# B of group 0's first two blocks in a buffer of its own, and a new order at the hand-over from the tiles to the groups

## The chip, the cores and the metric

The kernel runs on one core of one Trainium2 chip. Its time is the device time of one execution in microseconds (us); kernels are compared by the median of several runs. The trace is one profiled execution, with times counted from the start of its span. The engines are TensorE (PE; its weight loads are a track of their own, PEld), VectorE (DVE), ScalarE (ACT), GpSimd (POOL) and SyncE (SP). DMA is issued here by SP, ACT and POOL.

## The reference, cut to what matters

```
x = x + L0_ffn(L0_cond(x, weight, itok_B_3_7), ...)      # x: [128, 32, 512]
x = x + L1_ffn(L1_cond(x, ..., itok_B_2_6, 0), ...)

def L1_cond(x, ...):                                     # one of 16 LoRA sets for each sequence
    gate = x @ W_gate.T + 0.5 * (x @ A_gate[i].T) @ B_gate[i].T      # 512 -> 1376
    up   = x @ W_up.T   + 0.5 * (x @ A_up[i].T)   @ B_up[i].T
    act  = silu(gate) * up
    return act @ W_down.T + 0.5 * (act @ A_down[i].T) @ B_down[i].T  # 1376 -> 512
```

L0 is linear in x. The kernel folds it into one 512x512 matrix for each of eight adapters; L1_ffn, linear but for a softmax over four experts, is joined with W_down into one table w2. A float32 product is made of three products of a high and a low part, so each weight and each activation is split into `hi` (copied by ACT) and `lo` (subtracted by DVE).

## The kernel before, in words

The program runs through three stages. First it builds the joined tables, sorts the sequences and makes the adapter matrices `c_hi`, `c_lo`. Then it applies them to **tiles** of four sequences (128 rows): SP loads `xs` (line 545, four DMAs a tile, three buffers), ACT and DVE split it into `xh` and `xl`, PE multiplies (lines 638 to 640), DVE evacuates `x1o` (`evac_x1`, line 1462) and ACT stores it to memory (`store_x1`, line 1036). Beside the first tiles GpSimd loads the four rows of w_up (`stage`, line 1715, each when an earlier tile or stage is done), then the A tables of group 0 (`agu`, line 1718, eight DMAs), then after tile 12 the first three blocks of w_gate (`wg_first`, line 1720), and after the stores of 16 tiles the first group's rows (`xo`, line 1727).

Last come 16 **groups** of eight sequences (256 columns). A group runs over 11 blocks f of the 1376 channels (block 0 has 96 channels, the others 128). For each block PE does `base(g, f)` (line 800: 24 matmuls, the half of w_up and the half of w_gate), then `lora_b(g, f)` (line 838: B times t, into the same bank), then `down(g, f - 2)` (line 863). ACT makes b_hi, the silu, the hi part of A-down and of the activation; DVE makes b_x, the product, and the lo parts. t, the product of A and x, comes out of the end of base(g, 0); DVE masks it (`t_f`, line 1549), ACT copies it (t_hi, t_x) and DVE subtracts (t_x). In group 0, ACT and DVE also split the w2 rows and four pieces of w_gate in each of the first blocks (split_wg(3 + f) at the end of block f, for f from 0 to 3). Only the first group loads and splits these; the tables over which `wg_hi`, `w2`, `bst` (B) and `ad` (A-down) lie hold the adapter matrices until the last tile is done, and so the loads of bst and ad wait for `wg_hi_ready`.

All engines run hand-written programs in order, and wait on semaphores. At the hand-over from the last tile to group 0 the order is this:

- SP, on the first `wg_hi_ready`: half of `bst[0]` (four DMAs of 92 KB, line 433), then the w2 rows 0 and 1 once three blocks of w_gate are split (line 585), then `ad` (eight DMAs, line 464), then `bst[1]`.
- POOL, on the first `wg_hi_ready`: the other half of `bst[0]` (line 1732), then the four pieces `wg_raw` of w_gate, 512 KB each (line 1735).
- ACT: wg blocks 0 and 1, `store_x1` of the last tile, wg block 2, b_hi of block 0, t.
- DVE: wg blocks 0 and 1, `evac_x1` of the last tile, the mask, b_x of block 0, wg block 2, t.

`bst[0]` holds B for blocks 0 to 5, so b_hi of block 0 waits for all eight of its loads.

Of the kernel before, what the change touches and what calls it, by code (L numbers as in the profile page):

```python
# [32 lines left out]
P = 128  # L33
NB, SEQ, D = 128, 32, 512
NA, NE, R40 = 8, 3, 40
# [103 lines left out]
def adaln_ffn_program(nc, d, out):  # L139
    ctx = ExitStack()  # L140
    with ctx:
# [3 lines left out]
        def dram(name, shape):  # L145
# [18 lines left out]
        adapter_at = Z.place("adapter_at", [1, NA], I32)  # L164

        counts = Z.place("counts", [1, 8], I32)
# [92 lines left out]
        xo0 = T2.place("xo0", [P, 2, D], F32)  # L259

# [57 lines left out]
        first_agu_loaded, first_x1_loaded, first_b_loaded = (  # L318
            sem(n) for n in ("first_agu_loaded", "first_x1_loaded", "first_b_loaded"))
# [91 lines left out]
        def _(sp):  # L411
# [161 lines left out]
            load_b(0, slots, 0, range(SPT))  # L573
# [15 lines left out]
            load_ad_whole(slots)  # L589
# [359 lines left out]
        def _(act):  # L949
# [176 lines left out]
            def split_b(g, par, f):  # L1126
                h, k = int(f >= FH[0]), (par + f) % 2
                if f == 0:
                    if isinstance(g, int) and g == 0:
                        act.wait_ge(first_b_loaded, 16 * SPT)  # L1130
                    act.wait_ge(bst_loaded[0], 16 * GB * g + 16 * SPT)
                elif f == FH[0]:
                    act.wait_ge(bst_loaded[1], 16 * GB * (g + 1))
                wait(act, gu_done, g * FB + f - 1)
                c0 = FO[f] - FO[h * FH[0]]
                copy(b_hi[k][:, :, 0:FW[f]], bst[h][:, :, c0:c0 + FW[f]]).then_inc(b_hi_ready, 1)
# [16 lines left out]
            split_wg(1)  # L1153
            store_x1(last_tile + 1, 1)
            split_wg(2)
            split_b(0, 0, 0)
            split_t(0)

# [74 lines left out]
        def _(dve):  # L1233
# [325 lines left out]
            def split_b(g, par, f):  # L1559
                h, k = int(f >= FH[0]), (par + f) % 2  # L1560
                c0 = FO[f] - FO[h * FH[0]]
                dve.wait_ge(b_hi_ready, g * FB + f + 1)
                dve.scalar_tensor_tensor(b_x[k][:, :, 0:FW[f]], b_hi[k][:, :, 0:FW[f]].bitcast(F32), b_sign[:, bass.ds(g, 1)],  # L1563
                                         bst[h][:, :, c0:c0 + FW[f]], ALU.mult, ALU.add).then_inc(b_x_ready, 1)
# [11 lines left out]
            evac_x1(last_tile + 1, 1, last_tile * 8)  # L1576
            set_mask(0)
            split_b(0, 0, 0)
            split_wg(2)
            split_t(0, 0)  # L1580
# [122 lines left out]
        def _(pool):  # L1703
# [12 lines left out]
            pool.wait_ge(order_ready, 7)  # L1716
            for j, lora in enumerate(of_first(lora_slot, NC2)):
                pool.dma_start(agu[:, j, :], d["a_gu"][lora]).then_inc(first_agu_loaded, 16)
            pool.wait_ge(tile_done, 2 * KC + 4)
# [9 lines left out]
            loras = of_first(lora_slot, NC2)  # L1729
            pool.wait_ge(wg_hi_ready, 1)  # L1730
            for j in range(SPT, GB):
# [63 lines left out]
```

## Time and profile before

| | |
|---|---|
| median of 3 runs | 1121.86 us (1120.6 to 1123.93) |
| the profiled execution | 1124.46 us, of which its span is 1122.8 us |
| PE busy | 1087.5 us, 97% of the span |
| DVE, ACT, POOL busy | 552.6 us, 454.7 us, 16.6 us |
| granted TensorE clock, mean | 0.986 of full speed |
| DMA | 109.05 MB; 97 GB/s in the mean |

The page cuts the span into 40 slices of 28 us. The tiles lie in the fifth to the eighth slice, the hand-over at the end of the eighth, the first blocks of group 0 in the ninth, and everything after is more blocks and groups of the same kind, with PE busy in nine tenths or more of every slice but the last. PE, which is nearly always busy, sets the time; what is to be read is where it stands still or runs at the lower clock. A row of a timeline gives the start, the duration, the engine, the line, the operation with its output and inputs, and in brackets how long the engine was idle before it and what ended that. The DMA-issuing instructions of SP and ACT are in rows of their queues (SPq, ACTq).

### The profile page before, as it was taken

Reading aid. Unit: us, or ns where it says so; the run is one execution under the profiler, and the core shown is the slowest. Engines: PE = TensorE matmul, PEld = TensorE weight load, DVE = VectorE, ACT = ScalarE, POOL = GpSimd, SP = SyncE. Lnnn points to the kernel's source line nnn. Section 1 sums busy time; section 2 is a strip of 40 time slices with the busy share of each in tenths; the row PEclk is TensorE's granted clock in tenths of the full one; section 3 lists DMA queues with packets and bytes.
Section 4 is the critical chain, followed back from the end, with each engine's and each line's share of the span. In section 5 each row is a group of like instructions: output and inputs, shape, how many; then the busy total and the mean of one; then the engine's idle time right before and its main releaser. Section 6 shows DMA issues by size and latency. Waiting matters only on the chain.

```text
span 1122.8 us, 26344 instructions
## 1 busy us (share of the span) xinstructions
PE 1087.5 (97%) x7998; PEld 1047.5 (93%) x7999; DVE 552.6 (49%) x1600; ACT 454.7 (40%) x1266; POOL 16.6 (1%) x33
## 2 busy tenths in 40 slices
PE   6999999959999999999999999999999999999996
PEld 6788778859999999999999999999999999999996
DVE  4556554455645453545454535354536354545443
ACT  4243332344444443534353525353535344434342
POOL 0000011000000000000000000000000000000000
PEclk9899999979999999999999999999999999999998
DMA  8342576473332222322232323222332233232301
GB/s 295 142 137 66 157 246 217 142 209 105 81 86 72 78 73 73 80 73 79 61 88 67 83 62 84 69 77 65 81 75 71 69 82 78 74 76 75 79 25 29
DMA packets 116563, 109.05 MB, mean 97 GB/s; under 512 B 51490, under 2 KB 87586, under 8 KB 115518
## 3 DMA queue, kind: packets, MB, share of 16 engines
q1 hardware_dynamic: 107502, 87.19, 28.6%
q10 hardware_dynamic: 6928, 12.76, 3.1%
q0 software_dynamic: 1984, 7.06, 2.3%
q8 instruction: 100, 1.64, 0.6%
q14 instruction: 49, 0.40, 0.1%
HBM read 86.05 MB, written 20.88 MB: 95 GB/s over the span
## 4 chain that ended last, share of the span: by engine, by line
PE 91%; DMA 3%; SPq 3%; issue 1%; ACT 1%; DVE 1%; DVEq 0%; ACTq 0%
PE bank L800 44%; PE bank L863 25%; PE bank L638 4%; PE bank L639 4%; PE bank L640 4%; PE bank L838 4%; DMA bdn<-in_b_down 1%; PE bank L756 1%; SPq L545 1%; PE bank L897 1%; PE bank L898 1%; DMA xs<-in_x 1%; PE bank L880 1%; DMA bst<-in_b_gu 0%; DMA ad<-in_a_down 0%
## 5 line engine op out<-in xcount | busy, mean ns | idle before, releaser
L1669 DVE TENSOR_TENSOR sg<-sg,bank 128x256 f32<-128x256 f32 (+1 forms) x176 | 73.6, 418 | 263.6 <-ACT sg L1197 263.6
L800 PE MATMUL bank<-xt_hi,wu_hi 128*128 128x256 f32 x704 | 200.2, 284 | 0.0
L800 PE MATMUL bank<-xt_hi,wu_lo 128*128 128x256 f32 x704 | 199.9, 284 | 0.0
L800 PE MATMUL bank<-xt_lo,wu_hi 128*128 128x256 f32 x704 | 199.8, 284 | 0.0
L800 PE MATMUL bank<-xt_hi,wg_hi 128*128 128x256 f32 x704 | 198.8, 282 | 0.2 <-DVE wg_lo L1243 0.2
L800 PE MATMUL bank<-xt_hi,wg_lo 128*128 128x256 f32 x704 | 198.8, 282 | 0.0
L800 PE MATMUL bank<-xt_lo,wg_hi 128*128 128x256 f32 x704 | 198.6, 282 | 0.0
L1197 ACT ACTIVATE sg<-bank 128x256 f32<-128x256 f32 (+1 forms) x176 | 67.3, 382 | 311.9 <-PE bank L838 311.9
L863 PE MATMUL bank<-w_hi,act_hi 128*128 128x274 f32 (+1 forms) x704 | 158.3, 306 | 0.0
L863 PE MATMUL bank<-w_hi,act_lo 128*128 128x274 f32 (+1 forms) x704 | 152.2, 298 | 0.0
L863 PE MATMUL bank<-w_lo,act_hi 128*128 128x274 f32 (+1 forms) x704 | 151.8, 297 | 0.0
L800 PEld LDWEIGHTS bank<-xt_hi,wu_hi 128*128 128x128 f32 x704 | 135.7, 193 | 0.3 <-DVE sg L1669 0.2
L800 PEld LDWEIGHTS bank<-xt_lo,wu_hi 128*128 128x128 f32 x704 | 135.7, 193 | 0.0
L800 PEld LDWEIGHTS bank<-xt_hi,wu_lo 128*128 128x128 f32 x704 | 135.6, 193 | 0.0
L800 PEld LDWEIGHTS bank<-xt_hi,wg_hi 128*128 128x128 f32 x704 | 134.2, 191 | 0.3 <-ACT wg_hi L951 0.3
L800 PEld LDWEIGHTS bank<-xt_lo,wg_hi 128*128 128x128 f32 x704 | 133.9, 190 | 0.0
L800 PEld LDWEIGHTS bank<-xt_hi,wg_lo 128*128 128x128 f32 x704 | 133.9, 190 | 0.0
L863 PEld LDWEIGHTS bank<-w_hi,act_hi 128*128 128x128 f32 (+1 forms) x704 | 113.7, 191 | 1.2
L863 PEld LDWEIGHTS bank<-w_lo,act_hi 128*128 128x128 f32 (+1 forms) x704 | 114.8, 190 | 0.0
L863 PEld LDWEIGHTS bank<-w_hi,act_lo 128*128 128x128 f32 (+1 forms) x704 | 114.4, 190 | 0.0
L951 ACT ACTIVATE act_hi<-sg 128x256 fp32r<-128x256 f32 (+1 forms) x176 | 73.5, 418 | 70.9 <-DVE sg L1669 70.9
L1563 DVE SCALAR_TENSOR_TENSOR b_x<-b_hi,b_sign,bst 128x256 fp32r<-128x256 f32 (+1 forms) x176 | 83.5, 475 | 27.0 <-ACT b_hi L951 25.9
(232 smaller groups left out, 1604.4 us busy)
## 6 DMA issues: line engine op xcount, KB each, us to landing
bst<-in_b_gu SPq DMA_DIRECT2D x124, 92.0 KB, 2.9
bst<-in_b_gu SPq DMA_DIRECT2D x128, 80.0 KB, 2.6
xs<-in_x SPq DMA_DIRECT2D x136, 64.0 KB, 2.1
x_sorted<-x1o ACTq DMA_DIRECT2D x34, 256.0 KB, 2.5
out<-xo SPq DMA_DIRECT2D x124, 64.0 KB, 1.6
xo<-x_sorted SPq DMA_DIRECT2D x120, 64.0 KB, 1.8
agu<-in_a_gu SPq DMA_DIRECT2D x120, 64.0 KB, 1.9
ad<-in_a_down SPq DMA_DIRECT2D x120, 48.0 KB, 1.8
```

Source lines behind the costliest of these rows:

```text
L545: sp.dma_start(xs[k][:, j, :, :], d["x"][b]).then_inc(xs_loaded[k], 16)
L638: pe.matmul(dst, lhs[0], rhs[0], start=start, stop=False)
L639: pe.matmul(dst, lhs[0], rhs[1], start=False, stop=False)
L640: return pe.matmul(dst, lhs[1], rhs[0], start=False, stop=stop)
L756: last = pe.transpose(m_bank[u][:, c * P:(c + 1) * P], xo[par][:, u, c * P:(c + 1) * P], ident[:, :])
L800: return pe.matmul(dst[:, q * GT:(q + 1) * GT], w[k][:, c, cols], (xt_hi, xt_lo)[m][:, c, :], start=(at == 0), stop=False, skip_group_chec ...
L838: last = pe.matmul(dst[0:FW[f], q * GT:(q + 1) * GT], b[0:rows, q, 0:FW[f]], t[0:rows, q, :], start=False, stop=(q == 1 and n == len(terms ...
L863: last = pe.matmul(bank[2 * u + h][:, a:b], lhs, table[0:w, f, c0 + a:c0 + b], start=(f == 0 and table is w2_hi and lhs is a_hi), stop=(f ...
L951: return act.activation(dst, src, ACT.Copy)
L1197: act.activation(sg[k][0:FW[f], :], gu_bank[k][0:FW[f], 0:GT], ACT.Silu).then_inc(silu_done, 1)
L1563: dve.scalar_tensor_tensor(b_x[k][:, :, 0:FW[f]], b_hi[k][:, :, 0:FW[f]].bitcast(F32), b_sign[:, bass.ds(g, 1)], bst[h][:, :, c0:c0 + FW[f ...
L1669: dve.tensor_tensor(s, s, gu_bank[k][0:FW[f], GT:2 * GT], ALU.mult).then_inc(mul_done, 1)
```

## The change

B of blocks 0 and 1 (224 columns of each of eight adapters, 28 KB each) gets a buffer `b_first` that overlies nothing which is in use during the tiles, and GpSimd loads it after the first group's rows. To make room, two small tables move under the mask. The rest of `bst[0]`, columns 224 to 736 (64 KB for each adapter), is loaded by GpSimd, all eight of them; SP loads none of it, and loads `ad` first on `wg_hi_ready`, ahead of the w2 rows. ACT and DVE take b_hi, b_x and t of block 0 ahead of w_gate's third block and of the last tile's evacuation and store. GpSimd's `agu` now waits for tile 12, and `wg_first` for tile 16.

ACT, from the second block of w_gate on. Before:

```order
L951 ACTIVATE wg_hi<-wg_first 128x4x128 [waits wg_first_loaded]
L1036 ISA [waits x1_ready]
L1036 DMA x_sorted<-x1o_131 128x512
L951 ACTIVATE wg_hi<-wg_first 128x4x128 [waits wg_first_loaded]
L951 ACTIVATE b_hi_139<-bst_155 128x2x96 [waits bst_loaded0,first_b_loaded]
...
L951 ACTIVATE t_hi<-t_f 32x512 [waits t_f_ready]
L951 ACTIVATE t_x<-t_f 32x512 x2
...
L951 ACTIVATE b_hi_140<-bst_155 128x256
```

and now:

```order
L950 ACTIVATE wg_hi<-wg_first 128x4x128 [waits wg_first_loaded]
L950 ACTIVATE b_hi_140<-b_first 128x2x96 [waits first_b_loaded]
L950 ACTIVATE wg_hi<-wg_first 128x4x128 [waits wg_first_loaded]
...
L950 ACTIVATE t_hi<-t_f 32x512 [waits t_f_ready]
L950 ACTIVATE t_x<-t_f 32x512 x2
...
L1035 ISA [waits x1_ready]
L1035 DMA x_sorted<-x1o_131 128x512
L950 ACTIVATE b_hi_141<-b_first 128x256
```

b_hi of block 0 reads b_first and stands ahead of the third w_gate block; the store of the last tile, with its wait for DVE, now stands between t and b_hi of block 1.

DVE at the same place (x1o_131 is the last tile's evacuation). Before:

```order
L1462 TENSOR_TENSOR x1o_131<-bank,bias_132 128x512 [waits x1_stored1,tile_done]
L1536 TENSOR_TENSOR mask<-key_at,key_slot 128x256
L1563 SCALAR_TENSOR_TENSOR b_x_141<-b_hi_139,b_sign,bst_155 128x2x96 [waits b_hi_ready]
L1243 TENSOR_TENSOR wg_lo<-wg_first,wg_hi 128x4x128 [waits wg_hi_ready]
...
L1549 SCALAR_TENSOR_TENSOR t_f<-mask,bank 32x512 [waits mask_ready,lora_a_done]
L1243 TENSOR_TENSOR t_x<-t_f,t_hi 32x512 [waits t_hi_ready]
```

and now:

```order
L1537 TENSOR_TENSOR mask<-key_at,key_slot 128x256
L1565 SCALAR_TENSOR_TENSOR b_x_142<-b_hi_140,b_sign,b_first 128x2x96 [waits b_hi_ready]
...
L1550 SCALAR_TENSOR_TENSOR t_f<-mask,bank 32x512 [waits mask_ready,lora_a_done]
L1244 TENSOR_TENSOR t_x<-t_f,t_hi 32x512 [waits t_hi_ready]
...
L1244 TENSOR_TENSOR wg_lo<-wg_first,wg_hi 128x4x128 [waits wg_hi_ready]
L1461 REGISTER_ALU
L1463 TENSOR_TENSOR x1o_131<-bank,bias_132 128x512 [waits x1_stored1,tile_done]
```

The evacuation and the third w_gate block moved behind t.

GpSimd after the first group's rows, up to its last instruction. Before (the row of bst_155 stands four times):

```order
L1732 ISA [waits wg_hi_ready]
L1732 DMA bst_155<-in_b_gu 16x2x736
...
L1735 DMA wg_raw<-in_w_gate 128x4x256 x4
```

and now (the rows of b_first and of bst_156 stand eight times each):

```order
L1734 DMA b_first<-in_b_gu 16x2x224
...
L1737 ISA [waits wg_hi_ready]
L1737 DMA bst_156<-in_b_gu 16x2x512
...
L1741 DMA wg_raw<-in_w_gate 128x4x256 x4
```

Between the wait and the first piece of wg_raw there are eight DMAs where there were four.

The diff, without the declarations:

```diff
@@ SP @@
             sp.wait_ge(wg_hi_ready, 1)
-            load_b(0, slots, 0, range(SPT))
+            load_ad_whole(slots)
...
             load_w2(0)
             load_w2(1)
-            load_ad_whole(slots)
             load_b(0, slots, 1)
@@ ACT, split_b @@
-                if f == 0:
-                    if isinstance(g, int) and g == 0:
-                        act.wait_ge(first_b_loaded, 16 * SPT)
-                    act.wait_ge(bst_loaded[0], 16 * GB * g + 16 * SPT)
+                first = isinstance(g, int) and g == 0
+                if first and f in (0, 2):
+                    act.wait_ge((first_b_loaded, first_bst_loaded)[f // 2], 16 * GB)
+                elif f == 0:
+                    act.wait_ge(bst_loaded[0], 16 * GB * g)
...
-                copy(b_hi[k][:, :, 0:FW[f]], bst[h][:, :, c0:c0 + FW[f]]).then_inc(b_hi_ready, 1)
+                src = b_first if first and f < 2 else bst[h]
+                copy(b_hi[k][:, :, 0:FW[f]], src[:, :, c0:c0 + FW[f]]).then_inc(b_hi_ready, 1)
@@ ACT, hand-over @@
             split_wg(1)
+            split_b(0, 0, 0)
+            split_wg(2)
+            split_t(0)
             store_x1(last_tile + 1, 1)
-            split_wg(2)
-            split_b(0, 0, 0)
-            split_t(0)
@@ DVE, hand-over @@
             split_wg(1)
-            evac_x1(last_tile + 1, 1, last_tile * 8)
             set_mask(0)
             split_b(0, 0, 0)
+            split_t(0, 0)
             split_wg(2)
-            split_t(0, 0)
+            evac_x1(last_tile + 1, 1, last_tile * 8)
@@ POOL @@
             pool.wait_ge(order_ready, 7)
+            pool.wait_ge(tile_done, 2 * KC + 4)
             for j, lora in enumerate(of_first(lora_slot, NC2)):
                 pool.dma_start(agu[:, j, :], d["a_gu"][lora]).then_inc(first_agu_loaded, 16)
-            pool.wait_ge(tile_done, 2 * KC + 4)
+            pool.wait_ge(tile_done, N_EARLY)
             pool.dma_start(wg_first[:, :, :], d["w_gate"][:, :, 0:WGC]).then_inc(wg_first_loaded, 16)
...
             loras = of_first(lora_slot, NC2)
+            for j in range(GB):
+                pool.dma_start(b_first[j * R:(j + 1) * R, :, :], d["b_gu"][loras[j]][:, :, 0:FO[2]]).then_inc(first_b_loaded, 16)
             pool.wait_ge(wg_hi_ready, 1)
-            for j in range(SPT, GB):
-                pool.dma_start(bst[0][j * R:(j + 1) * R, :, :], d["b_gu"][loras[j]][:, :, 0:FHC[0]]).then_inc(first_b_loaded, 16)
+            for j in range(GB):
+                pool.dma_start(bst[0][j * R:(j + 1) * R, :, FO[2]:FHC[0]], d["b_gu"][loras[j]][:, :, FO[2]:FHC[0]])\
+                    .then_inc(first_bst_loaded, 16)
```

(2 * KC + 4 is 12, N_EARLY is 16, GB is 8, SPT is 4, FO[2] is 224, FHC[0] is 736.)

## Rows read from the trace of the kernel before

**Rows 1.** Timeline of PE, group 0, blocks 0 to 5

```profile
223.00 0.28 PE L800 MATMUL bank<-xt_hi,wg_lo 128*128 128x256 f32 x1
...
233.15 0.71 PE L838 MATMUL bank<-t_x,b_x 96*96 96x256 f32 x2 [6.98 <-ACT t_x L951]
...
234.78 0.58 PE L800 MATMUL bank<-xt_hi,wu_hi 128*128 128x256 f32 x1
...
243.56 0.77 PE L838 MATMUL bank<-t_x,b_x 96*128 96x256 f32 x2 [4.37 <-DVE b_x L1563]
...
250.29 0.40 PE L838 MATMUL bank<-t_x,b_x 96*128 96x256 f32 x2
...
259.75 0.40 PE L838 MATMUL bank<-t_x,b_x 96*128 96x256 f32 x2
```

**Rows 2.** Timeline of ACT, the hand-over and block 0

```profile
223.28 0.63 ACT L951 ACTIVATE wg_hi<-wg_first 128x512 fp32r<-128x512 f32 x1 [1.88 <-DVE x1o L1462]
228.81 0.36 ACT L951 ACTIVATE b_hi<-bst 128x192 fp32r<-128x192 f32 x1 [4.89 <-DMA bst<-in_b_gu]
...
232.92 0.42 ACT L951 ACTIVATE b_hi<-bst 128x256 fp32r<-128x256 f32 x1
...
239.55 0.40 ACT L951 ACTIVATE w_hi<-ad 128x64 fp32r<-128x64 f32 x2 [5.28 <-DMA ad<-in_a_down]
...
240.72 1.04 ACT L951 ACTIVATE wg_hi<-wg_raw 128x1024 fp32r<-128x1024 f32 x1
```

**Rows 3.** Timeline of DVE, the hand-over

```profile
222.04 0.68 DVE L1462 TENSOR_TENSOR x1o<-bank,bias 128x512 f32<-128x512 f32 x1
...
230.25 0.69 DVE L1549 SCALAR_TENSOR_TENSOR t_f<-mask,bank 32x512 f32<-32x512 f32 x1
231.64 0.69 DVE L1243 TENSOR_TENSOR t_x<-t_f,t_hi 32x512 fp32r<-32x512 f32 x1 [0.69 <-ACT t_hi L951]
```

**Rows 4.** Timeline of POOL, its DMA issues

```profile
143.33 1.71 POOL L1718 DMA_DIRECT2D agu<-in_a_gu  x3 [1.15 <-issue]
...
149.59 0.54 POOL L1718 DMA_DIRECT2D agu<-in_a_gu  x1 [2.61 <-issue]
153.96 0.54 POOL L1718 DMA_DIRECT2D agu<-in_a_gu  x1 [3.84 <-issue]
...
221.31 1.15 POOL L1732 DMA_DIRECT2D bst<-in_b_gu  x2 [41.84 <-ACT wg_hi L951]
...
224.08 0.80 POOL L1735 DMA_DIRECT2D wg_raw<-in_w_gate  x1 [0.28 <-issue]
...
242.41 0.75 POOL L1735 DMA_DIRECT2D wg_raw<-in_w_gate  x1 [5.56 <-issue]
```

**Rows 5.** Timeline of SP's queue, the loads of A-down

```profile
231.35 4.08 SPq L464 DMA_DIRECT2D ad<-in_a_down  x8
```

**Rows 6.** DMA issues: how many, KB each, median us to landing; whole span

```profile
wg_raw<-in_w_gate POOLq DMA_DIRECT2D x4, 512.0 KB, 5.7
```

**Rows 7.** DMA issues of 242 to 243 us, the fourth piece alone

```profile
wg_raw<-in_w_gate POOLq DMA_DIRECT2D x1, 512.0 KB, 4.1
```

**Rows 8.** Timeline of PE, the tile that starts late

```profile
151.46 0.49 PE L638 MATMUL bank<-c_hi,xh 128*128 x1 [2.76 <-DVE xl L1243]
```

**Rows 9.** Chain that ended last, start and us, before that tile

```profile
142.63 7.31 DMA xs<-in_x
```

**Rows 10.** DMA issues of 130 to 136 us, the third row of w_up

```profile
stage<-in_w_up POOLq DMA_DIRECT2D x1, 688.0 KB, 4.9
```

**Rows 11.** DMA issues of 142 to 148 us, the fourth row of w_up

```profile
stage<-in_w_up POOLq DMA_DIRECT2D x1, 688.0 KB, 7.6
```

**Rows 12.** Windows: busy of PE, PEld, DVE, ACT, POOL, granted clock, DMA share, GB/s

```profile
142.00:148.00 6.00, 6.00 (x28) 4.87 (x27) 3.69 (x7) 2.21 (x4) 3.41 (x7) 1.00 0.97 277
152.30:155.80 3.50, 3.50 (x10) 2.72 (x9) 2.62 (x4) 1.47 (x2) 0.54 (x1) 0.51 0.59 185
243.50:247.90 4.40, 4.34 (x19) 4.38 (x20) 3.85 (x10) 2.98 (x8) 0.00 (x0) 0.50 0.81 249
```

More of the change, by code:

```diff
@@ L163, in adaln_ffn_program @@
         mask_down = Z.place("mask_down", [P, 2, DR], F32)
-        adapter_at = Z.place("adapter_at", [1, NA], I32)
-        counts = Z.place("counts", [1, 8], I32)
+        adapter_at = before.place("adapter_at", [1, NA], I32)
+        counts = before.place("counts", [1, 8], I32)
         N_USED, N_PAIRS, LAST_TILE, N_STORED, N_SPLIT = range(5)
@@ L259, in adaln_ffn_program @@
         xo0 = T2.place("xo0", [P, 2, D], F32)
+        b_first = T2.place("b_first", [P, 2, FO[2]], F32)
         t_f = Region(nc, Y.at, top).place("t_f", [P, 2, GT], F32)
@@ L317, in adaln_ffn_program @@
         wg_hi_ready, wg_lo_ready, wu_tail_ready = sem("wg_hi_ready"), sem("wg_lo_ready"), sem("wu_tail_ready")
-        first_agu_loaded, first_x1_loaded, first_b_loaded = (
-            sem(n) for n in ("first_agu_loaded", "first_x1_loaded", "first_b_loaded"))
+        first_agu_loaded, first_x1_loaded, first_b_loaded, first_bst_loaded = (
+            sem(n) for n in ("first_agu_loaded", "first_x1_loaded", "first_b_loaded", "first_bst_loaded"))
         w2_loaded = [sem(f"w2_loaded{k}") for k in range(2)]
@@ L1562, in split_b @@
                 dve.wait_ge(b_hi_ready, g * FB + f + 1)
+                src = b_first if isinstance(g, int) and g == 0 and f < 2 else bst[h]
                 dve.scalar_tensor_tensor(b_x[k][:, :, 0:FW[f]], b_hi[k][:, :, 0:FW[f]].bitcast(F32), b_sign[:, bass.ds(g, 1)],
-                                         bst[h][:, :, c0:c0 + FW[f]], ALU.mult, ALU.add).then_inc(b_x_ready, 1)
+                                         src[:, :, c0:c0 + FW[f]], ALU.mult, ALU.add).then_inc(b_x_ready, 1)
             def split_ad(g, f):
```

## The prediction

> **What bounds the kernel now.** I began with the page's slices: PE is the bound nearly everywhere, and its slices fall short at the tiles and at the hand-over to group 0. The change touches those two places alone, so I read the chain of waits there and then each engine's timeline, PE first.
>
> At the hand-over PE ends its second base at 233.15 - 6.98 = 226.17 us and then stands still for 6.98 us; lora_b of block 0 starts at 233.15, and lora_b of block 2 comes after a second stop of 4.37 us, at 243.56 [rows 1]. The first stop goes back to B: ACT waited 4.89 us for bst, took b_hi of block 0 only at 228.81, and t stands behind that in the order of ACT and DVE, although what t needs, the end of base(0, 0), was there at 223.3 [rows 1, 2]. The second stop goes back to A-down: ACT waited 5.28 us for ad, until 239.55, and behind that stand the w_gate piece (240.72) and b_hi of block 2 [rows 2]. After each stop PE runs some microseconds at the lower of its two levels, 1.2 GHz instead of 2.4 (0.50 granted from 243.5 to 247.9) [rows 12]. From block 3 on PE has no stop: lora_b of block 3 and of block 5 start at 250.29 and 259.75, that is two blocks in 9.46, or 4.73 us a block [rows 1]. What comes after 259.75 is the same in both kernels, so **the start of lora_b of block 5 is the mark** against which I count.
>
> At the tiles PE waited 2.76 us at 151.46 [rows 8]. The chain goes there through an xs load that took 7.31 us [rows 9], while the DMA engines were 97% busy at 277 GB/s [rows 12]. After that stop PE again ran at half clock, 0.51 from 152.3 to 155.8 [rows 12].
>
> **The change part by part, the hand-over.** *B early.* b_first is loaded right after the first group's rows, long before its use, so ACT's wait of 4.89 is gone, and t is bound by the end of base(0, 0) at 223.28. From t_f to lora_b it took 233.15 - 230.25 = 2.9 us [rows 1, 3]. The t_f of the new kernel starts at 223.4, which gives lora_b(0, 0) at 226.3: right behind base(0, 1), and the first stop is gone.
>
> *What now stands on the way to block 1.* DVE's third w_gate block and the evacuation (0.68 us each) now come after t_x, which ends 231.64 + 0.69 - 230.25 = 2.1 after t_f [rows 3]: 223.4 + 2.1 + 1.4 = 226.9. ACT's store waits for that; before, ACT's next work began 223.28 - 222.72 = 0.56 after the evacuation's end [rows 2, 3]. So b_hi of block 1 starts at 227.4, and base(0, 2) 234.78 - 232.92 = 1.86 later [rows 1, 2], at 229.3 against 234.78: a new stop of some 2 us on PE, in place of 7. At full clock this base takes 24 matmuls, some 2.9 us, and ends at 232.2.
>
> *A-down first.* Before, 239.55 - 231.35 = 8.2 us went by from the first issue to the use [rows 2, 5]. SP is now released together with POOL, at about 221.3 [rows 4]: A-down is there at 229.5 or sooner. Nothing waits for it there for more than a microsecond. The w2 rows 0 and 1, behind it on SP's queue, wait as before for the third w_gate block, now ready at 226.2, which is past SP's last A-down issue (221.3 + 4.1).
>
> *What is late next: wg_raw.* At the end of block 0, ACT splits the first piece of w_gate, and b_hi of block 2 stands behind it. POOL issues four more DMAs ahead of that piece. They cost (224.08 - 221.31) / 4 = 0.69 us each [rows 4], so the piece goes out at 224.08 + 2.8 = 226.85 and lands 5.7 later [rows 6], at 232.55. From the split's start to lora_b of block 2 it took 243.56 - 240.72 = 2.84 [rows 1, 2]: now 235.4, and PE has stood still for 3 us. In the order of POOL the fourth piece left (242.41 - 224.08) = 18.33 us after the first [rows 4]: now at 245.2. It landed in 4.1 [rows 7], at 249.3, and lora_b of block 5 follows at 249.3 + 2.84 = **252.1**. PE's own work allows 235.4 + (259.75 - 243.56) = 251.6 [rows 1], with the slow stretch behind its stop as before; so PE and the pieces arrive nearly together. Gain: 259.75 - 252.1 = **7.6 us**. Ends: with 5.7 for the last piece 253.7, a gain of 6.0; if the pieces are no bound and the clock stays high (block 2 to 3 in 4.73 instead of 6.73), 249.6, a gain of 10.1.
>
> **The tiles.** Six of the eight agu loads went out behind the fourth row of w_up [rows 4], 6 x 64 KB in a stretch that was full at 277 GB/s: 1.4 us of the DMA engines' time [rows 12]. They now go after tile 12, at some 160 us. The bounds: nothing, if the xs load was late by the row of w_up alone; or the whole, 2.76 of waiting and the slow stretch behind it, whose 3.5 us at half clock hold what takes 1.75 at full clock, together 4.5. For the whole speaks that the third row of w_up landed in 4.9 and the fourth, with agu beside it, in 7.6 [rows 10, 11]. I take the middle way: 1.4 us of traffic less, the wait falls to 1.4, and after so short a stop the clock does not fall (1.75): **3.1 us**. wg_first after tile 16 and the eight b_first loads I cost at nothing: PE has the tiles' work beside them, and they are wanted only at the hand-over. If that cover fails, it costs a stop like the one at 151.46, 4.5 us.
>
> **The sum.** 7.6 + 3.1 = 10.7 us. Against the profiled execution's own 1124.46 that is 1113.8; that execution lies 2.6 above the median, and what it had extra the trace does not say. From the median, 1121.86 - 10.7 = **1111 us**.
>
> **The rivals.** *The early stop stays.* The xs load is held by the row of w_up, and agu takes only its share. For it: 688 KB of w_up in the same queue came first. Then of the 4.5 us only 0 to 1.4 come back, 1121.86 - 7.6 - 0.7 = 1113.6. The Trainium skill, "DMA: Bandwidth & Descriptors", section "Queues, rings and completion order", says that each DMA engine takes its queues in turn, a packet from each; by that rule a load in GpSimd's queue slows xs by its share alone, which would make this rival's 1113.6. The trace does not agree for the fourth row of w_up: 4.9 us and agu's 1.4 make 6.3, not 7.6 [rows 10, 11].
>
> *GpSimd stalls on its eight pieces.* The last two agu loads were issued after pauses of 2.61 and 3.84 us [rows 4], as if too many were in flight. If the new eight pieces meet the same, 6.4 us, the first wg_raw goes out at 233.3 and the mark is 258.5: only 1.2 of the 7.6 are left, 1121.86 - 4.3 = 1117.6. Against it: a piece has 32 rows (16 partitions, two each), an agu load 128.
>
> *The early loads collide at their new place (slower).* agu, wg_first, the group's rows and b_first now follow each other from 160 to 185 us, beside xs and the stores. If each of three bursts starves xs as at 151.46, PE stops three times, 3 x 4.5 = 13.5 us, against a gain of 7.6 that is left: 1121.86 + 5.9 = 1127.8. It decides from two such stops on (9.0 lost, 1123.3). Against it: no row of w_up runs there, which made up most of the bytes at 142 to 148.
>
> *The change does nothing that counts*: the pieces of wg_raw arrive later still, by their own traffic or by A-down's, and PE is held to the old mark: 1120.
>
> **How the numbers follow.** Forecast 0.60 at 1111 (its own range 1107 to 1115); the early stop stays 0.20, at 1113.6; GpSimd stalls 0.10, at 1117.6; nothing that counts 0.06; slower 0.04. The range takes in the bounds of both terms: with all of 10.1 + 4.5 it is 1107, and with 6.0 and nothing of the tiles it is 1116; the stall and the two last cases, 0.20 together, are left out. Faster or slower by 0.3%, 3.4 us, is about what a measurement of this kernel can tell from no change; the first three cases lie under 1118.5, so faster has 0.60 + 0.20 + 0.10 = 0.90, no change 0.06, slower 0.04.
>
> **What would show it.** In the new profile: lora_b of block 0 within a microsecond behind base(0, 1); then a stop of some 2 us ahead of block 1 whose chain runs through DVE's x1o and ACT's store; ACT's wait at block 2 on wg_raw and no longer on ad; lora_b of block 5 some 26 us after base(0, 1) ends, where it was 33.6; and PE's stop near 150 us under 1.5 us, with no half clock behind it. I am wrong if POOL shows pauses between its eight pieces, if the stop near 150 us is as long as before, or if a stop of PE appears between 160 and 196 us, where it had none.

## The result, and the profile of the changed kernel

The changed kernel takes 1117.8 us (median of six runs, 1116.82 to 1120.07) against 1121.34 for the kernel before (six runs): a ratio of 0.9965, 95% interval 0.9951 to 0.998. A second set gave 1116.86 against 1122.4, ratio 0.9954 (0.9939 to 0.9969). So it is faster by 0.35 to 0.46%, 3.5 to 5.5 us, where 10.7 us were forecast; 1117.8 lies outside the range of 1107 to 1116. The profiled execution took 1120.07 us, 1118.4 of it span, at a mean granted clock of 0.988.

Timeline of PE, changed kernel, from the first product with w_gate in group 0 on (compare rows 1; line numbers are one less for PE):

```profile
220.89 0.36 PE L799 MATMUL bank<-xt_hi,wg_hi 128*128 128x256 f32 x1 [0.17 <-DVE wg_lo L1244]
...
225.49 0.45 PE L837 MATMUL bank<-t_x,b_x 96*96 96x256 f32 x2
...
227.84 0.47 PE L837 MATMUL bank<-t_x,b_x 96*128 96x256 f32 x2 [1.90 <-DVE b_x L1565]
...
236.84 0.77 PE L837 MATMUL bank<-t_x,b_x 96*128 96x256 f32 x2 [4.01 <-DVE b_x L1565]
...
254.72 0.47 PE L837 MATMUL bank<-t_x,b_x 96*128 96x256 f32 x2 [1.13 <-DVE b_x L1565]
```

The first stop of 6.98 us is gone, and the new one of 1.90 ahead of block 1 is there as forecast. But lora_b of block 2 still waits 4.01 us, and the mark, lora_b of block 5, comes at 254.72, not 252.1. Who ends these waits is seen on ACT (compare rows 2):

```profile
228.40 0.40 ACT L950 ACTIVATE w_hi<-ad 128x64 fp32r<-128x64 f32 x2 [1.03 <-DMA ad<-in_a_down]
...
233.99 1.06 ACT L950 ACTIVATE wg_hi<-wg_raw 128x1024 fp32r<-128x1024 f32 x1 [2.79 <-DMA wg_raw<-in_w_gate]
...
251.86 1.06 ACT L950 ACTIVATE wg_hi<-wg_raw 128x1024 fp32r<-128x1024 f32 x1 [2.81 <-DMA wg_raw<-in_w_gate]
```

A-down is waited for only 1.03 us, and the pieces of wg_raw are what comes late; ACT waits for each of the four. On POOL, which issues them (compare rows 4), each one goes out less than half a microsecond after ACT starts to split the one before:

```profile
220.51 2.92 POOL L1737 DMA_DIRECT2D bst<-in_b_gu  x5 [33.84 <-ACT wg_hi L950]
223.83 1.73 POOL L1737 DMA_DIRECT2D bst<-in_b_gu  x3 [0.40 <-issue]
225.82 0.80 POOL L1741 DMA_DIRECT2D wg_raw<-in_w_gate  x1 [0.26 <-issue]
234.41 0.77 POOL L1741 DMA_DIRECT2D wg_raw<-in_w_gate  x1 [7.80 <-issue]
239.94 0.75 POOL L1741 DMA_DIRECT2D wg_raw<-in_w_gate  x1 [4.76 <-issue]
245.28 0.76 POOL L1741 DMA_DIRECT2D wg_raw<-in_w_gate  x1 [4.59 <-issue]
```

The first piece went out when it was expected to, but took 8.1 us to land where 5.7 were forecast [rows 6]; the fourth took 6.6, not 4.1 [rows 7]. DMA issues (count, KB each, us to landing) of 225.5 to 226 us and of 245 to 245.5 us, and the windows in which the first piece is under way (last columns: granted clock, DMA share, GB/s):

```profile
wg_raw<-in_w_gate POOLq DMA_DIRECT2D x1, 512.0 KB, 8.1
```

```profile
wg_raw<-in_w_gate POOLq DMA_DIRECT2D x1, 512.0 KB, 6.6
```

```profile
224.00:228.00 4.00, 2.04 (x15) 1.67 (x15) 2.85 (x5) 1.92 (x4) 2.14 (x4) 1.00 1.15 178
228.00:232.00 4.00, 4.00 (x21) 3.89 (x21) 1.47 (x5) 1.37 (x4) 0.00 (x0) 0.57 1.02 311
232.00:236.00 4.00, 0.84 (x8) 0.63 (x6) 0.92 (x1) 1.92 (x5) 0.77 (x1) 0.91 1.04 182
```

From 224 to 236 us the DMA engines are taken all the time (share 1.02 to 1.15). Beside the piece run the end of A-down, the rest of bst[0], two w2 rows, the last tile's store and, from 226.52, the eight loads of bst[1]. At the tiles, PE's late start did not go away, it moved (compare rows 8 and 9): timeline of PE, and the chain of waits.

```profile
135.72 0.49 PE L637 MATMUL bank<-c_hi,xh 128*128 x1 [2.18 <-DVE xl L1244]
```

```profile
127.23 6.98 DMA xs<-in_x
```

It now falls on the second row of w_up instead of the fourth, with an xs load of 6.98 us, and agu nowhere near it (158 us).

**Two intervals for the comparisons.** The time at which the tiles start differs by up to 4 us between executions, whatever the kernel. So I count the *tiles* from the issue of the first w_up row to the first product with w_gate in group 0, and the *hand-over* from there to lora_b of block 5. That product is what the expectations call group 0's first matmul; before, it stood at 221.62:

```profile
221.62 0.36 PE L800 MATMUL bank<-xt_hi,wg_hi 128*128 128x256 f32 x1 [0.17 <-DVE wg_lo L1243]
```

| kernel | tiles | to lora_b of block 2 | hand-over | median, us | ratio to before, 95% |
|---|---|---|---|---|---|
| before | 98.17 | 21.94 | 38.13 | 1121.34 | 1 |
| changed | 98.51 | 15.95 | 33.83 | 1117.8 | 0.9965 (0.9951 to 0.998) |
| changed, again | 97.30 | 15.03 | 32.13 | 1116.86 | 0.9954 (0.9939 to 0.9969) |
| tiles_alone | 99.53 | 21.10 | 38.40 | 1122.11 | 1.0009 (0.9997 to 1.002) |
| rows_apart | 96.08 | 15.14 | 32.19 | 1115.9 | 0.9955 (0.9943 to 0.9968) |
| x1o_early | 97.92 | 16.13 | 32.86 | 1117.97 | 0.9969 (0.9952 to 0.9987) |
| ad_back | 95.81 | 18.61 | 34.91 | 1118.24 | 0.997 (0.9956 to 0.9984) |
| bst1_late | 97.72 | 14.18 | 30.04 | 1116.11 | 0.9951 (0.9938 to 0.9964) |
| wg_on_sp | 97.56 | 14.28 | 31.92 | 1115.95 | 0.9943 (0.9928 to 0.9957) |
| bst_sp_late | 95.42 | 16.69 | 32.75 | 1116.95 | 0.995 (0.9934 to 0.9966) |
| combined | 97.63 | 15.03 | 32.34 | 1116.84 | 0.9947 (0.9927 to 0.9967) |
| late_apart | 95.44 | 14.23 | 30.45 | 1115.32 | 0.9935 (0.9921 to 0.995) |
| lean | 96.55 | 13.45 | 30.47 | 1115.07 | 0.9934 (0.9919 to 0.995) |
| wg_ahead | 96.97 | 12.68 | 28.60 | 1113.0 | 0.992 (0.9906 to 0.9933) |

The rows from tiles_alone on are the experiments of the sections that follow, by the labels in their headings. The first three columns are of one profiled execution each. Medians are compared within a row's own ratio: the kernel before ran beside each set, at 1121.09 to 1122.88. In the two traces of the changed kernel the hand-over is 4.3 and 6.0 us shorter than before, the tiles 0.3 longer and 0.9 shorter. From the mark to the end of the span it took 863.05 to 863.71 us in thirteen of the fourteen traces, so that what comes before the mark decides; wg_ahead, with 864.65, is the exception.

### The profile page after: what moved, and what is told of

Read it like the earlier page. It is cut to its first block, busy times and chain, and to the rows that moved or that the text cites. A ratio compares the mean times of both kernels' runs of the same rounds, so it can differ in the third digit from the quotient of the medians.

```text
span 1118.4 us, 26362 instructions
## 1 busy us (share of the span) xinstructions
PE 1087.6 (97%) x7998; PEld 1047.4 (94%) x7999; DVE 552.5 (49%) x1600; ACT 454.7 (41%) x1266; POOL 22.8 (2%) x45
## 3 DMA queue, kind: packets, MB, share of 16 engines
q8 instruction: 100, 1.64, 0.6%
## 4 chain that ended last, share of the span: by engine, by line
PE 88%; DMA 4%; issue 3%; SPq 2%; DVE 1%; ACT 1%; POOL 0%; DVEq 0%; ACTq 0%; POOLq 0%
PE bank L799 44%; PE bank L862 25%; PE bank L837 4%; PE bank L637 4%; PE bank L639 4%; PE bank L638 4%; DMA bdn<-in_b_down 1%; PE bank L755 1%; DMA xs<-in_x 1%; SPq L545 1%; PE bank L896 1%; PE bank L897 1%; DMA wg_raw<-in_w_gate 1%; DMA stage<-in_w_up 1%; PE bank L879 1%
## 5 line engine op out<-in xcount | busy, mean ns | idle before, releaser
L1244 DVE TENSOR_TENSOR act_lo<-sg,act_hi 128x256 fp32r<-128x256 f32 (+1 forms) x176 | 74.9, 426 | 37.4 <-ACT act_hi L950 37.4
```

Of the source, the lines that this page charges most:

```text
L1244: return dve.tensor_tensor(dst, src, hi.bitcast(F32), ALU.subtract)
```

## Experiments on the tiles

**agu and wg_first alone** (tiles_alone). The kernel before, with the moved waits and nothing else:

```diff
             pool.wait_ge(order_ready, 7)
+            pool.wait_ge(tile_done, 2 * KC + 4)
             for j, lora in enumerate(of_first(lora_slot, NC2)):
                 pool.dma_start(agu[:, j, :], d["a_gu"][lora]).then_inc(first_agu_loaded, 16)
-            pool.wait_ge(tile_done, 2 * KC + 4)
+            pool.wait_ge(tile_done, N_EARLY)
```

> The kernel before with one edit of the change alone: agu waits for tile 12, wg_first for tile 16. Theory 'rows' (the stop at the tiles is made by the rows of w_up together with xs and the stores, and agu has no part in it): PE still has one stop of 2 to 3 us somewhere between 125 and 155 us, at the same row as before or at another, with half clock behind it; time 1121.3 within 1 us, first matmul of group 0 within 0.5 us of 223.0. Theory 'agu' (as predicted): the stop falls to 1.4 us or less without half clock, time some 3 us less, 1118.3, and the whole gain of the changed kernel is this.

1122.11 us, ratio 1.0009 (0.9997 to 1.002): no gain. Timeline of PE, the two longest waits at the tiles, and the chain of waits ahead of the second:

```profile
147.07 0.79 PE L638 MATMUL bank<-c_hi,xh 128*128 x1 [2.15 <-DVE xl L1243]
...
179.82 0.50 PE L638 MATMUL bank<-c_hi,xh 128*128 x1 [1.01 <-DVE xl L1243]
```

```profile
171.79 6.43 DMA xs<-in_x
```

The first stop is 2.15 us long where it was 2.76, without agu, and at the third row of w_up: theory "agu" falls. The second, where the kernel before had none, follows wg_first, which now goes out at 170.98, 1.6 us after the last agu load. The granted clock stayed at 1.00 there (windows, 172 to 184 us). The edit moves agu and wg_first together, so the ratio is of both; that agu is not the maker of the stop is read from the trace. The first product with w_gate came at 224.62, 3.0 us later than before; 1.64 of that is a later start of the tiles. Theory "rows" had put it within 0.5 us of 223.0.

**The rows of w_up further apart** (rows_apart), on the changed kernel:

```diff
+        ROW_AT = (2, 5, 8, 10)
+        half_at = {t + h: (n, h) for n, t in enumerate(ROW_AT) for h in range(2)}
...
-                pool.wait_ge(tile_done, 2 * n + 1)
+                pool.wait_ge(tile_done, ROW_AT[n] - 1)
```

> The changed kernel, but the four rows of w_up are loaded after 1, 4, 7 and 9 tiles instead of 1, 3, 5 and 7, and split so much later. Theory 'rows' (they with xs and the stores ask for more than the DMA engines give): PE's stop of 2.18 us and the half clock behind it go, 2 to 4 us less than 1117.8, that is 1114 to 1116. Theory 'chance' (a late xs load comes from something else, such as SP's issue): a stop of about 2 us stays somewhere between 125 and 155 us, 1117.8. If the rows come too late for the split, ACT waits for stage instead and the time is up by the same 2 us.

No wait of PE over 0.4 us is left between 125 and 155 us, and the tiles take 96.08. But a wait of 1.05 us stands at 172.62, behind wg_first, and the median's ratio, 0.9955, is that of the second set of the changed kernel, 0.9954. So what the stop costs is no more than the runs can tell, and that the rows alone make it is not shown: two later traces with the rows apart have stops of 1.04 us (lean, 149.71) and 0.84 us (wg_ahead, 151.27), and one with the rows as they were has none over 0.6 (bst_sp_late). On the whole the longest stop between 125 and 155 us is shorter with the rows apart: up to 1.04 us in five traces, against 0.60 to 2.18 in seven.

**The changed kernel once more** (in the table "changed, again"), unedited:

> The changed kernel once more, for the tiles. Theory 'rows': its traces of the same program differ between executions in where PE stops at the tiles; the stop was at 135.72 (2.18 us), and in the kernels that have the same program up to group 0 at 145.16 (2.06), 151.01 (1.20) or nowhere above 0.5; this trace shows one of these again, not necessarily 135.72. Rival 'fixed place': again about 2.2 us near 135.7. The hand-over depends on no such chance: lora_b of block 5 33 to 34 us behind group 0's first matmul; time 1117.8 within 1 us.

Timeline of PE, the waits at the tiles:

```profile
147.93 0.49 PE L637 MATMUL bank<-c_hi,xh 128*128 x1 [0.83 <-DVE xl L1244]
...
174.24 0.49 PE L637 MATMUL bank<-c_hi,xh 128*128 x1 [1.54 <-DVE xl L1244]
```

Same program, other stops: 0.83 us at 147.93 in place of 2.18 at 135.72, and 1.54 behind wg_first (which took 7.6 us to land, against 6.2 in the first trace) where the first trace has no wait for xl. "Fixed place" falls. Over the seven traces that have the changed kernel's tiles, the tiles took 95.42 to 98.51 us, mean 97.2; over the five with the rows apart 95.44 to 97.63, mean 96.5. The hand-over, 32.13, was shorter than the expected 33 to 34: it varies too.

## Experiments on the hand-over

**The last tile's evacuation ahead of t** (x1o_early; DVE):

```diff
             split_b(0, 0, 0)
+            evac_x1(last_tile + 1, 1, last_tile * 8)
             split_t(0, 0)
             split_wg(2)
-            evac_x1(last_tile + 1, 1, last_tile * 8)
```

> The changed kernel, but DVE takes the last tile's evacuation ahead of t instead of behind the third w_gate block, so ACT's store of it need not wait. Theory 'pieces' (blocks 2 to 5 are set by when the wg_raw pieces land): PE's stop of 1.90 us ahead of lora_b of block 1 goes, but lora_b of block 2 still comes about 16 us, and lora_b of block 5 about 33.8 us behind group 0's first matmul, as in the changed kernel; time 1117.8. Rival 'the stop ahead of block 1 counts': lora_b of block 5 comes 1.9 us sooner, 31.9 us behind it, time 1115.9.

Timeline of PE:

```profile
225.09 0.47 PE L837 MATMUL bank<-t_x,b_x 96*128 96x256 f32 x2 [0.49 <-DVE b_x L1565]
235.58 0.77 PE L837 MATMUL bank<-t_x,b_x 96*128 96x256 f32 x2 [6.92 <-DVE b_x L1565]
```

The stop ahead of block 1 shrank from 1.90 to 0.49, and all of it came back at block 2 (6.92): 16.13 us to lora_b of block 2, time 1117.97. The stop that the forecast put on the path was no cost while the pieces were late.

**A-down behind the w2 rows again** (ad_back; SP):

```diff
             sp.wait_ge(wg_hi_ready, 1)
-            load_ad_whole(slots)
...
             load_w2(1)
+            load_ad_whole(slots)
             load_b(0, slots, 1)
```

> The changed kernel, but A-down goes behind the w2 rows 0 and 1 again, as before. Theory 'full engines' (what goes out ahead of the first wg_raw piece delays it, byte for byte): A-down's 704 KB leave the stretch ahead of 226 us, the first piece lands some 1 to 2 us sooner than 233.9, but now A-down, issued from 226.4 to 230.4, is there only at some 234, and ACT waits on it: lora_b of block 5 33.8 to 35 us behind group 0's first matmul, time 1118 to 1119. Rival 'A-down first is the gain' (as the prediction had it for the second stop): ACT waits some 5 us for A-down, lora_b of block 5 at 37 to 38 us, time 1121.

Timeline of ACT, and DMA issues of 222 to 223 us:

```profile
232.06 0.40 ACT L950 ACTIVATE w_hi<-ad 128x64 fp32r<-128x64 f32 x2 [8.14 <-DMA ad<-in_a_down]
```

```profile
wg_raw<-in_w_gate POOLq DMA_DIRECT2D x1, 512.0 KB, 6.4
```

Without A-down ahead of it the first piece lands in 6.4 us instead of 8.1 (7.2 to 8.3 in the four traces with all these loads as the change has them), but ACT now waits 8.14 for A-down itself. 34.91 us to the mark and 1118.24: A-down first was worth 1.1 to 2.8 us in the traces and nothing that the medians separate (0.997 against 0.9965).

**bst[1] out of the way** (bst1_late; SP loads it behind w2 row 4; the second group's rows and agu two blocks later):

```diff
             load_w2(1)
-            load_b(0, slots, 1)
...
                 load_w2(f)
+                if f == 4:
+                    load_b(0, slots, 1)
```

> The changed kernel, but SP loads bst[1] (640 KB) only behind w2 row 4, and the second group's rows and agu each two blocks later. Theory 'one by one': the first piece has less beside it and lands in some 6 us instead of 8.1, the second to fourth follow each other as they land; the fourth is there at some 248.5 instead of 251.8, lora_b of block 5 at 251.5, time 3 us less than 1117.8, that is 1115. Theory 'bytes' gives about the same, 1115. Theory 'the pieces' own length' (the traffic beside them does not matter): nothing changes, 1117.8.

Timeline of POOL, first and fourth piece, and of PE:

```profile
226.14 0.79 POOL L1742 DMA_DIRECT2D wg_raw<-in_w_gate  x1 [0.27 <-issue]
...
242.02 0.76 POOL L1742 DMA_DIRECT2D wg_raw<-in_w_gate  x1 [3.87 <-issue]
```

```profile
235.39 0.47 PE L838 MATMUL bank<-t_x,b_x 96*128 96x256 f32 x2 [3.72 <-DVE b_x L1566]
...
251.25 0.40 PE L838 MATMUL bank<-t_x,b_x 96*128 96x256 f32 x2
```

The first piece landed in 6.4 us, the fourth went out 15.88 us behind it where it had been 19.46, and the mark came 30.04 us behind the first product: 8.1 less than before, where 7.6 were forecast. The same holds across the traces: from the issue of the first piece to that of the fourth it is 18.68 to 19.46 us in the four that have bst[1] and A-down as the change has them, and 15.15 to 16.93 in the four with bst[1] late and the rest of bst[0] ahead of the pieces. "The pieces' own length" falls. The median, 1116.11, gained less than the trace, and its ratio does not stand apart from the changed kernel's two.

**The pieces on SP's queue** (wg_on_sp):

```diff
             load_ad_whole(slots)
+            load_wg(0)
...
             load_w2(1)
+            for r in (1, 2, 3):
+                load_wg(r)
             load_b(0, slots, 1)
...
-            for r in range(4):
-                dst, src = wg_piece(3 + r)
-                pool.dma_start(wg_raw[:, :, dst], d["w_gate"][:, :, src]).then_inc(wg_rest_loaded[r], 16)
```

> The changed kernel, but SP issues the four pieces wg_raw: the first behind A-down, the others behind the w2 rows 0 and 1. Theory 'one by one' (GpSimd puts out a piece of 512 KB only when the one before has landed, and blocks 2 to 5 wait for that): all pieces are there by 238 us, ACT no longer waits on wg_raw, lora_b of block 2 at about 233 instead of 236.84, lora_b of block 5 at about 247 instead of 254.72, time some 7 us less than the changed kernel's 1117.8, that is 1111. Theory 'bytes' (the DMA engines are full from 220 to 250 us, whoever issues): the fourth piece lands no earlier than 248, lora_b of block 5 comes at 253 or later, time 1116 to 1118.

Timelines of SP's queue and of ACT:

```profile
226.58 2.29 SPq L577 DMA_DIRECT2D wg_raw<-in_w_gate  x3
```

```profile
231.97 0.66 ACT L958 ACTIVATE w_hi<-w_stage 96x548 fp32r<-96x548 f32 x1 [3.29 <-DMA w_stage<-w_dram]
```

SP puts out three pieces in 2.29 us without waiting for any to land, and ACT never waits on wg_raw again; it now waits for w2 row 0, which runs beside them, and 4.66 us for row 2, which SP issues behind the pieces and bst[1]. The hand-over, 31.92, is about that of the changed kernel (32.13 to 33.83), not the 26 of "one by one": what was taken from one load came back at another. "Bytes" had the mark right (253.02), but not the fourth piece, which it put at 248 or later: the last of the three landed 12.9 us after its issue, at some 241. The Trainium skill, "DMA: Bandwidth & Descriptors", section "Issuing engines are not separate DMA queues", says that DMAs of all issuing engines run on the same 16 DMA engines and that spreading them saves only the time of issue. The trace agrees: three pieces at once took 8.7, 10.1 and 12.9 us, where in the changed kernel's two traces the second to fourth took 4.4 to 6.6 one at a time.

**GpSimd's first piece at once, the rest of bst[0] on SP** (bst_sp_late; on top of bst1_late):

```diff
             load_ad_whole(slots)
+            for j in range(GB):
+                sp.dma_start(bst[0][j * R:(j + 1) * R, :, FO[2]:FHC[0]], d["b_gu"][slots[j]][:, :, FO[2]:FHC[0]])\
+                    .then_inc(first_bst_loaded, 16)
...
-            for j in range(GB):
-                pool.dma_start(bst[0][j * R:(j + 1) * R, :, FO[2]:FHC[0]], d["b_gu"][loras[j]][:, :, FO[2]:FHC[0]])\
-                    .then_inc(first_bst_loaded, 16)
```

> bst1_late with one more edit: SP loads the rest of bst[0], behind A-down, so that GpSimd puts out the first wg_raw piece at once on wg_hi_ready, at some 220.8 instead of 226.1. Theory 'one by one': the pieces land at some 227, 232, 237 and 242, none is waited for, lora_b of block 5 comes 26 to 27 us behind group 0's first matmul instead of 30.0, time some 3 us under 1116.1, 1113. Theory 'full engines': the rest of bst[0] is now what comes late, near 232, ACT waits for that at block 2, lora_b of block 5 at 29 to 30 us, time 1115 to 1116.

Timeline of ACT:

```profile
233.01 0.66 ACT L954 ACTIVATE w_hi<-w_stage 96x548 fp32r<-96x548 f32 x1 [5.70 <-DMA w_stage<-w_dram]
```

The first piece was no longer waited for, but w2 row 0, which had to stand behind sixteen loads on SP's queue, came 5.70 us late. Both theories had the wrong load; the mark, 32.75, is worse than bst1_late's 30.04.

## Experiments that join the parts

**bst1_late, rows_apart and x1o_early together** (combined):

> bst1_late, rows_apart and x1o_early together on the changed kernel. If the w_up rows make the tiles' stop, and bytes beside the first wg_raw piece make the stop ahead of block 2, the two gains add: no stop over 0.5 us between 125 and 155 us, lora_b of block 5 30 us behind group 0's first matmul, time 1117.8 - 1.7 - 1.9 = 1114 by the medians of the two, 1112 by what their traces saved at each place (3.8 and 2.4). If the two gains were one and the same (chance between executions), 1116.

1116.84 us, 0.9947: the gains did not add. Timeline of PE, the longest wait at the tiles, and lora_b of blocks 2 and 3:

```profile
176.42 0.49 PE L640 MATMUL bank<-c_hi,xh 128*128 x1 [2.19 <-DVE xl L1247]
...
236.14 0.77 PE L840 MATMUL bank<-t_x,b_x 96*128 96x256 f32 x2 [5.83 <-DVE b_x L1568]
...
243.99 0.40 PE L840 MATMUL bank<-t_x,b_x 96*128 96x256 f32 x2
```

At the tiles the stop between 125 and 155 us is gone, but one of 2.19 stands behind wg_first. At the hand-over, with the stop of 1.9 us taken out, nearly the whole wait stands in one piece, 5.83 us, ahead of block 2, and behind it block 2 to 3 takes 7.85 us at the lower clock; in bst1_late, with waits of 1.89 and 3.72, it took 6.40 (4.74 at full clock). Windows of the first 4 us behind each stop, of combined and of bst1_late (the granted clock is the third number from the end):

```profile
236.50:240.50 4.00, 4.00 (x19) 4.00 (x19) 2.73 (x5) 2.75 (x7) 0.75 (x1) 0.50 0.48 148
```

```profile
235.50:239.50 4.00, 4.00 (x23) 3.96 (x24) 2.79 (x7) 2.89 (x7) 0.75 (x1) 0.68 0.47 147
```

At 0.50 PE is at 1.2 GHz throughout, at 0.68 for part of the window. That one long wait costs more clock than two short ones is not shown by this: with the same 1.89 us ahead of block 1, a wait of 8.16 us gave 6.84 us for block 2 to 3 (ad_back), and one of 3.01 gave 7.55 (lean). Timelines of PE, lora_b of blocks 2 and 3, of ad_back and of lean:

```profile
236.06 0.77 PE L837 MATMUL bank<-t_x,b_x 96*128 96x256 f32 x2 [8.16 <-DVE b_x L1565]
...
242.90 0.40 PE L837 MATMUL bank<-t_x,b_x 96*128 96x256 f32 x2
```

```profile
233.86 0.77 PE L841 MATMUL bank<-t_x,b_x 96*128 96x256 f32 x2 [3.01 <-DVE b_x L1569]
...
241.41 0.40 PE L841 MATMUL bank<-t_x,b_x 96*128 96x256 f32 x2
```

**Without x1o_early** (late_apart):

> bst1_late and rows_apart together on the changed kernel, without x1o_early. If x1o_early's earlier store, and one long stop in the place of two short ones, took back what the combined kernel should have gained, lora_b of block 5 comes 30 us behind group 0's first matmul as in bst1_late, no stop at the tiles, time 1114. If the gains do not add for another reason, 32 us and 1116 to 1117 as in the combined kernel.

30.45 us to the mark, no wait over 0.4 us at the tiles, 1115.32, against 1116.86 for the changed kernel on the same chip. The trace did as the first theory said, but the ratios of late_apart and combined overlap, so that x1o_early took something back is not shown.

**Two more loads held back** (lean; A-down of blocks 6 to 10 and w2 row 1):

```diff
-            load_ad_whole(slots)
+            load_ad(0, slots, 0)
...
-                    sp.wait_ge(wg_hi_ready, 3)
-                    sp.wait_ge(wg_lo_ready, 3)
+                    sp.wait_ge(wg_hi_ready, 3 + f)
+                    sp.wait_ge(wg_lo_ready, 3 + f)
...
                     load_b(0, slots, 1)
+                    load_ad(0, slots, 1)
...
-                    wait(act, ad_loaded[1], 16 * GB * g)
+                    act.wait_ge(ad_loaded[1], 16 * GB * (g + 1))
```

> late_apart, with two more loads held back: A-down of blocks 6 to 10 (320 KB) goes behind bst[1], and w2 row 1 (274 KB) waits until the first wg_raw piece is split. Theory 'full engines': some 0.6 MB fewer beside the first piece, at the 200 to 300 GB/s of that stretch 2 to 3 us, so it lands some 2 us sooner than in late_apart, lora_b of block 2 comes 12 us behind group 0's first matmul instead of 14, lora_b of block 5 at 28, time 1112. Rival 'the order of issue alone': w2 row 0, the first piece and the rest of bst[0] do not move, 14 and 30 us, time as late_apart.

Lora_b of block 2 came 13.45 us behind the first product, 0.8 sooner than in late_apart and not 2; the mark did not move (30.47), as block 2 to 3 took 7.55 us here and 6.41 in late_apart, and neither did the median (1115.07). The first piece went out at 225.34, 4.9 us behind the first product, and landed in 5.6: with part of the traffic gone, its place behind eight DMAs on POOL was left to try.

**The first piece ahead of the rest of bst[0]** (wg_ahead; POOL, on top of lean):

```diff
-            for j in range(GB):
-                pool.dma_start(bst[0][j * R:(j + 1) * R, :, FO[2]:FHC[0]], d["b_gu"][loras[j]][:, :, FO[2]:FHC[0]])\
-                    .then_inc(first_bst_loaded, 16)
             for r in range(4):
                 dst, src = wg_piece(3 + r)
                 pool.dma_start(wg_raw[:, :, dst], d["w_gate"][:, :, src]).then_inc(wg_rest_loaded[r], 16)
+                if r == 0:
+                    for j in range(GB):
+                        pool.dma_start(bst[0][j * R:(j + 1) * R, :, FO[2]:FHC[0]], d["b_gu"][loras[j]][:, :, FO[2]:FHC[0]])\
+                            .then_inc(first_bst_loaded, 16)
```

> The lean kernel, but GpSimd puts out the first wg_raw piece ahead of the eight DMAs for the rest of bst[0]. In lean that piece went out 5 us behind the first wg_hi_ready and landed some 5.6 us later. Theory 'its place in GpSimd's order' (the eight DMAs ahead cost it 5 us): it goes out at once, lands 6 us later and is there some 5 us sooner; if GpSimd can put out the small DMAs while the piece is under way, the rest of bst[0] is there some 10 us behind wg_hi_ready, lora_b of block 2 comes 11.5 us behind group 0's first matmul instead of 13.45, lora_b of block 5 at 27 to 28 instead of 30.47, time 1112 to 1113. Theory 'one by one for all': the small DMAs too must wait until the piece has landed, the rest of bst[0] is there only some 14 us behind wg_hi_ready, ACT waits for it at block 2, lora_b of block 2 at 16, of block 5 at 32, time 1117.

Timelines of POOL and of PE:

```profile
222.01 0.81 POOL L1742 DMA_DIRECT2D wg_raw<-in_w_gate  x1 [33.76 <-ACT wg_hi L954]
222.81 1.02 POOL L1745 DMA_DIRECT2D bst<-in_b_gu  x2
224.13 3.53 POOL L1745 DMA_DIRECT2D bst<-in_b_gu  x6 [0.30 <-issue]
227.76 0.80 POOL L1742 DMA_DIRECT2D wg_raw<-in_w_gate  x1
234.26 0.75 POOL L1742 DMA_DIRECT2D wg_raw<-in_w_gate  x1 [5.70 <-issue]
```

```profile
235.13 0.47 PE L841 MATMUL bank<-t_x,b_x 96*128 96x256 f32 x2 [0.89 <-DVE b_x L1569]
...
251.05 0.40 PE L841 MATMUL bank<-t_x,b_x 96*128 96x256 f32 x2
```

The eight small DMAs go out while the piece is under way; the second piece follows at 227.76 without a wait, the first having landed in 5.3 us. The stop ahead of block 2 is down to 0.89 us, the mark comes at 28.60, some 9.5 us sooner than before, and the time is 1113.0 us. The interval of its ratio, 0.992 (0.9906 to 0.9933), lies below both of the changed kernel's, so it is faster than both kernels; from lean the medians do not separate it. In its trace 0.9 to 1.6 us of the gain are lost behind the mark, where PE waits 0.85 us ahead of block 7 and ACT 5.68 us for a w2 row that now stands behind bst[1] and the second half of A-down on SP's queue. "One by one for all" falls: the eight small DMAs did not wait for the piece.

## Why the prediction was wrong, point by point

- *B early*: right. lora_b of block 0 follows base(0, 1) without a stop.
- *What now stands on the way to block 1*: right in mechanism and size (1.90 us, through x1o and the store), but it is not a term of the time while the pieces are late: x1o_early took it away and won nothing.
- *A-down first*, "Nothing waits for it there for more than a microsecond": 1.03 us. But its 704 KB now run ahead of the first piece, which the step did not charge: without them the piece lands in 6.4 us instead of 7.2 to 8.3 (ad_back).
- *What is late next: wg_raw*: the mechanism was right, the size was off. The step that failed is "the piece goes out at 224.08 + 2.8 = 226.85 and lands 5.7 later" [rows 6], with "It landed in 4.1 [rows 7]" for the fourth. Counted from the first product with w_gate, the first piece went out 4.9 us behind it (forecast 5.2) and landed in 8.1, the fourth went out at 24.4 (forecast 23.6) and took 6.6. Together the fourth landed some 3.3 us late, and 7.6 became 4.3. In the second trace the first piece took 7.2, the fourth went out at 23.6, as forecast, and took 5.6: there 7.6 became 6.0. So what failed in both is the landing time. It was taken over from a trace in which other loads ran beside those pieces; the diff moved A-down, the rest of bst[0] and bst[1] to that place. Taking loads away again shortens it: the first piece took 6.4 us without A-down (ad_back), 6.4 without bst[1] (bst1_late and late_apart, but 7.2 in combined), and 5.6 with more held back (lean). bst1_late's gain of 8.1 in the hand-over meets the forecast 7.6 partly by luck: its first and fourth piece took 6.4 and 5.9 us, not 5.7 and 4.1, while the second and third took 4.1 and 4.3.
- The rival *nothing that counts* named this very thing, late pieces by A-down's traffic, and had only a chance of 0.06 since it was priced as all or nothing. Its mechanism should have stood in the sum, as a longer landing.
- *GpSimd stalls on its eight pieces*: did not happen (pause of 0.40 us).
- *The tiles*, "I take the middle way: ... 3.1 us": this step fell whole. (By rows 4 all eight agu loads went out behind the fourth row of w_up, six of them by 147 us.) With the waits of agu and wg_first moved and nothing else the time did not change (ratio 1.0009, tiles_alone), and a stop of 2.15 us stood at another row. The rival *the early stop stays* was right on this. The prediction's objection to it, that the fourth row landed in 7.6 and not 6.3 [rows 10, 11], falls: with agu away the third row still took 7.8 us (tiles_alone). The Trainium skill, "DMA: Bandwidth & Descriptors", section "Queues, rings and completion order", says that each DMA engine takes its queues in turn. That fits the stop of 2.15 us which stayed without agu.
- *wg_first after tile 16 ... I cost at nothing*: missed by a little. Behind wg_first PE now waits 0.5 to 2.2 us for xl in eight of the thirteen traces that have it moved; before, it did not. The slower rival that this belongs to needed two stops of 4.5 us, which did not come.
- The sum: 10.7 forecast, of which 3.1 (tiles) were not there and 1.6 to 3.3 (hand-over, 4.3 to 6.0 for 7.6) went to the landing of the pieces. That leaves 4.3 to 6.0 by the traces; the two sets of runs give 3.5 and 5.5. The failed steps are thus two: the 3.1 us of the tiles, whose cause was wrong, and the 5.7 and 4.1 us of landing, which were too short. The last step, "From the median, 1121.86 - 10.7", has a weakness that the runs leave open: the losses were read in an execution of 1124.46 us, 3.1 above the median of 1121.34, and no trace shows how much of them an execution at the median has.

Open: why the w_up rows catch xs at one row in one execution and at another in the next, and what sets the clock behind a stop. That bst1_late's trace gains more than its median has a plain reason in part: its profiled execution (1116.11) lies at its median, and that of the kernel before 3.1 us above its own, so the two executions differ by 8.35 us and the medians of that set by 5.5. Each trace is one execution, and the hand-over of the changed kernel alone differed by 1.7 us between two.

## What to carry to other kernels

When a change moves loads, the landing time of a transfer that stays cannot be copied from the old trace: list what will be under way beside it, and price the transfer with that. In these traces, where the DMA engines are taken nearly all the time, two things shortened the hand-over: fewer bytes ahead of what is needed next, and the needed one first. Moving a load to another issuing engine made another load late. And a stop seen once in one trace of a program is not yet a place: look for it in a second execution before pricing its removal.

## What the runs showed of the hardware

- GpSimd put a 512 KB piece out only once the one before had landed (7.80, 4.76 and 4.59 us of waiting ahead of the second to fourth piece, with no wait between them in the program), but put eight DMAs of 64 KB out beside one under way; SP put out three pieces of 512 KB in 2.29 us. Size alone does not decide: the last of the eight agu loads, 64 KB too, went out after a pause of 3.40 us in the changed kernel.
- A full DMA share is not a number of bytes: 178 GB/s at a share of 1.15 and 311 at 1.02 in neighbouring windows of the changed kernel. Which loads make the difference was not tried.
- The length of a stop did not by itself set the clock behind it: behind 2.15 us of waiting the granted clock was 0.50 (tiles_alone, 147 to 149 us), behind 2.19 it was 1.00 (combined, 176 to 178 us). Why is not shown.
